# A GRU graph kernel: the statistics of a new token tile cut into three parts around the state update

### Which function is being tuned?

```python
def reference(x, adj, nodemask, ...):          # x (8, 1024, 128), adj (8, 1024, 1024)
    x = x + gnn(_layernorm(x, axis=-1), adj, nodemask, ...)
    x = x + ffn(_layernorm(x, axis=-1), ...)
    return x

def gnn(x, adj, mask, weight, w_ih, w_hh, b_ih, b_hh):
    A = (adj != 0).astype(x.dtype)
    h = x
    for l in range(weight.shape[0]):           # 5 layers
        m = jnp.einsum('bnd,de->bne', h, weight[l])
        agg = jnp.einsum('bij,bid->bjd', A, m)
        h = _gru_cell(agg, h, w_ih, w_hh, b_ih, b_hh)
    return h * mask[..., None]

def _gru_cell(m, h, w_ih, w_hh, b_ih, b_hh):
    i_r, i_z, i_n = jnp.split(m @ w_ih.T + b_ih, 3, axis=-1)
    h_r, h_z, h_n = jnp.split(h @ w_hh.T + b_hh, 3, axis=-1)
    r = sigmoid(i_r + h_r); z = sigmoid(i_z + h_z)
    n = tanh(i_n + r * h_n)
    return (1.0 - z) * n + z * h
```

### Which lines change?

In the slots with a new tile, four of the eight bn_stats stay in front of the state update, the other four go behind hT, and the eight bn_aggr go behind hT_lo. The work, its operands and the number of instructions stay the same.

```diff
--- before.py
+++ after.py
@@ -921,9 +921,12 @@
                         if not last and edge == "tail" and q < 2:
                             compare(p, l, 2 * q)
                             compare(p, l, 2 * q + 1)
-                        if edge == "" and isinstance(l, int) and not last:
+                        new_tokens = edge == "" and isinstance(l, int) and not last
+                        if new_tokens:
                             dve.wait_ge(xn_loaded[h], 16 * p + 16)
-                            token_stats(dve, KB, xn[h], stat6, mv1[h], stats_step, 4 * p + 3 + h, stats_done)
+                            dve.wait_ge(stats_done, 4 * p + 2 + h)
+                            for k in range(HK):
+                                nc.vector.bn_stats(stat6[:, k, :], xn[h][:, k, :])
                         if edge == "tail" and q == 3 and not last:
                             dve.wait_ge(x1_done, 4 * p + 2)
                             token_stats(dve, KB, xbuf[0], stat6, mv2[0], stats_step, 4 * p + 5, stats_done)
@@ -940,6 +943,10 @@
                         nc.vector.tensor_tensor(gate_z[h][:], gate_z[h][:], diff[:], ALU.mult).then_inc(zd_done, 1)
                         dve.wait_ge(zd_done, s + 1)
                         nc.vector.tensor_tensor(hT[lane][:, half(h)], cand[h][:], gate_z[h][:], ALU.add).then_inc(h_done, 1)
+                        if new_tokens:
+                            for k in range(HK, KB):
+                                ins = nc.vector.bn_stats(stat6[:, k, :], xn[h][:, k, :])
+                            ins.then_inc(stats_step, 1)
                         if last and edge == "" and not isinstance(l, int):
                             split_expert(l, q)
                         if edge == "head" and q < 2:
@@ -951,6 +958,12 @@
                             dve.wait_ge(hT_hi_done[lane], 2 * n + 2)
                             nc.vector.tensor_tensor(hT_lo[lane][:, half(h)], hT[lane][:, half(h)], exact(hT_hi[lane][:, half(h)]),
                                                     ALU.subtract).then_inc(hT_ready[lane], 1)
+                        if new_tokens:
+                            dve.wait_ge(stats_step, 4 * p + 3 + h)
+                            detach(dve)
+                            for k in range(KB):
+                                ins = nc.vector.bn_aggr(mv1[h][:, k, :], stat6[:, k, :])
+                            ins.then_inc(stats_done, 1)
 
                     def pair(p, last):
                         slot(p, 0, 2, "", last)
```

### Where does the old version spend its time?

One profiled execution on the slowest core, in us unless ns is written; L12 is line 12 of the kernel. 1 busy time (PEld: TensorE's weight loads), 2 busy tenths in 40 slices (PEclk: granted clock), 3 DMA queues, 4 the chain that ended last, 5 costly groups with the idle time before them and its releaser, 6 DMA issues. The chain is left out here.

```text
span 846.7 us, 12236 instructions
## 1 busy us (share of the span) xinstructions
PE 796.1 (94%) x3707; PEld 648.6 (77%) x3707; DVE 664.4 (78%) x1378; ACT 459.2 (54%) x706; POOL 278.9 (33%) x282
## 2 busy tenths in 40 slices
PE   5999999999999999999999999999999997999983
PEld 3777888888778888887788888888888875777762
DVE  6878776778987767789877677878776685899996
ACT  3735444576344445763444458645554343898982
POOL 2454000007773000077730000772000014376776
PEclk9999999999999999999999999999999995999997
DMA  9761223212632132125322321234323003356422
GB/s 298 266 206 69 94 71 108 99 39 69 186 118 93 68 111 87 49 68 186 118 93 68 111 79 57 60 114 149 131 99 93 19 1 118 108 161 187 125 87 63
DMA packets 61519, 91.57 MB, mean 108 GB/s; under 512 B 4578, under 2 KB 38066, under 8 KB 61490
## 3 DMA queue, kind: packets, MB, share of 16 engines
q1 hardware_dynamic: 56578, 76.51, 27.8%
q0 software_dynamic: 4032, 14.68, 5.6%
q10 hardware_dynamic: 880, 0.04, 0.1%
HBM read 74.57 MB, written 16.65 MB: 108 GB/s over the span
## 5 line engine op out<-in xcount | busy, mean ns | idle before, releaser
L466 PE MATMUL ps_agg<-a_mat,nat_hi 128*128 128x512 f32 x608 | 238.1, 392 | 1.7 <-DVE nat_lo L911 1.7
L466 PE MATMUL ps_agg<-a_mat,nat_lo 128*128 128x512 f32 x608 | 236.7, 389 | 0.0
L466 PEld LDWEIGHTS ps_agg<-a_mat,nat_hi 128*128 128x128 f32 x608 | 114.1, 188 | 26.1 <-DVE nat_lo L911 2.5
L466 PEld LDWEIGHTS ps_agg<-a_mat,nat_lo 128*128 128x128 f32 x608 | 114.2, 188 | 23.5
L724 ACT ACTIVATE hT_hi<-hT 128x512 fp32r<-128x512 f32 x62 | 39.2, 632 | 141.5 <-DVE hT L942 141.5
L126 POOL TENSOR_SCALAR rstd<-mv 128x8 f32<-128x8 f32 x12 | 4.9, 405 | 335.9 <-DVE mv L110 334.9
L900 DVE SCALAR_TENSOR_TENSOR cand<-ps_hn,bias_hh,cand 128x512 f32<-128x512 f32 x78 | 58.5, 749 | 70.1 <-ACT cand L691 69.9
L707 ACT ACTIVATE cand<-cand,bias_ih 128x512 f32<-128x512 f32 x78 | 56.6, 725 | 92.9 <-DVE cand L903 92.9
L691 ACT ACTIVATE cand<-ps_r,bias_rz 128x512 f32<-128x512 f32 x78 | 53.6, 688 | 78.8 <-PE ps_r L484 78.2
L952 DVE TENSOR_TENSOR hT_lo<-hT,hT_hi 128x512 fp32r<-128x512 f32 x62 | 47.5, 766 | 39.5 <-ACT hT_hi L724 39.5
L484 PE MATMUL ps_in<-agg_hi,w_cur 128*128 128x512 f32 x160 | 69.5, 435 | 0.0
(11 more groups left out here) (243 smaller groups left out, 1790.4 us busy)
## 6 DMA issues: line engine op xcount, KB each, us to landing
a_raw<-in_adj_dram SPq DMA_DIRECT2D x50, 512.0 KB, 3.4
w_cur<-wc_dram SPq DMA_DIRECT2D x38, 384.0 KB, 3.7
w_sel<-w_split_dram SPq DMA_DIRECT2D x32, 256.0 KB, 3.4
a_next<-in_adj_dram SPq DMA_DIRECT2D x8, 512.0 KB, 8.4
xbuf<-in_x_dram POOLq DMA_DIRECT2D x8, 512.0 KB, 5.2
w_split_dram<-a_next POOLq DMA_DIRECT2D x8, 512.0 KB, 3.7
out_dram<-res SPq DMA_DIRECT2D x16, 256.0 KB, 2.3
xn<-in_x_dram SPq DMA_DIRECT2D x7, 512.0 KB, 5.3
```

The costliest lines, as they stand in the source:

```text
L466: mm = nc.tensor.matmul(ps_agg[h][:], part[lane][:, k, :], a_mat[lane][:, k, half(h)], start=(k == 0 and part is nat_hi), stop=(k == KB - ...
```

### How long did it take before?

| | before |
|---|---|
| time, median of 3 | 848.54 us |
| profiled execution: its time / its span | 848.31 / 846.7 us |
| TensorE (PE) busy | 796.1 us, 94%, 3707 instructions |
| VectorE (DVE) busy | 664.4 us, 78% |
| ScalarE (ACT) busy | 459.2 us, 54% |
| GpSimd (POOL) busy | 278.9 us, 33% |
| granted TensorE clock, mean | 0.979 |

### What was expected?

TensorE was taken to bound the graph network, idling where VectorE brings new tokens' state late. 848.5 less 7.3 us of stalls gives 841.2; with 0.4 us left for remaining stalls, 841.6 us, range 840.3 to 844.3.

### Faster or slower?

Change in run time: -0.78%.

The changed kernel takes 842.37 us (median of 6 runs, 841.09 to 845.38) against 849.36 us for the kernel before in the same six rounds (848.48 to 850.11). The ratio is 0.9922, with a 95% interval of 0.9903 to 0.994: faster by 0.8%, some 7 us. The profiled execution of the changed kernel took 841.09 us, its span is 839.5 us against 846.7.

A forecast was written before the change was run, and what follows sets the result against it.

The forecast's parts named there:

- The sum: Graph network: stalls of 0.52 + 0.72 us in the first pair, 2.03 + 1.00 in each other two, 7.3 us together.
- idle time of TensorE in six slots: First three pairs, two slots each: TensorE idles because VectorE brings the state late, e.g. 1.87 and 0.84 us in the second.
- 0.16 us more for each stall: Matmuls shown as 0.39 us start 0.23 us apart, so each TensorE stall costs some 0.16 us above its idle figure.
- The 0.4 us that the prediction left for stalls that stay: Allowance of 0.4 us for TensorE stalls remaining after the change, added to 841.2 us.
- moving half the statistics brings the state 1.54 us sooner: VectorE before hT: statistics hold the state back 2.36 us, half the bn_stats take 0.82, so hT comes 1.54 us sooner.
- The step by which diff, gate_z and hT should be through by about 229 us: Pairs two and three: earlier VectorE work finishes ahead of GpSimd's z_fold at 229.10, so the 2.03 us stall goes whole.
- The warning for the other side: VectorE stays behind, hT_lo and nat_lo still meet GpSimd's additions, waits reappear a slot later: 851 us; chance of slower 0.02.
- The price of what was added: VectorE: four bn_stats fill a 0.76 us wait for hT_hi; aggregates delay agg_lo and cand by about 0.6 us, mostly slack.

### Why was the prediction right?

The prediction was 841.6 us, with 840.3 to 844.3 as its range; the kernel took 842.37. It took off 6.9 us from 848.5; measured against the 849.36 us of the kernel before in the same rounds, 7.0 us went.

The sum was right. It took the idle time of TensorE in six slots, 0.16 us more for each stall because matmuls overlap, and came to 7.3 us; by the starts of the matmuls these stalls were 7.29 us, and after the change none of the six is left. The graph network became 7.5 us shorter. The 0.4 us that the prediction left for stalls that stay were not needed: 0.1 us stayed in a slot.

Main cause. TensorE lost 7.3 us because VectorE brought the new state (hT) and the low parts of its tokens (nat_lo) late, and some 5.5 us of this came from two things together: eight statistics in front of the state update, and GpSimd's additions, beside which the update then ran. VectorE's diff, gate_z, hT and hT_lo, which read both inputs from SBUF, were held until about 0.55 us after an addition had ended. Taking either away removes most or all of it. With the old order kept and these additions left out, the kernel took 842.89 us (ratio 0.9918), as much as the change gives, and the six stalls fell to 1.8 us, the share of the statistics without a collision. With the additions kept and the new order, the six stalls are gone: the change takes 1.6 us of statistics from in front of the state in each of two slots in a row, which brings diff and gate_z through before the additions begin. With the additions left out as well, the new order gains only another 1.8 us on the graph network (639.4 us to 637.6).

The prediction saw both parts. It said that moving half the statistics brings the state 1.54 us sooner (1.58 measured) and that this covers the first pair, where GpSimd adds nothing; its stalls of 0.52 and 0.73 us did go. What it left out there is that VectorE had also waited 0.98 us for the load of the new tile before the first of these statistics, so the first pair's stall was not due to the statistics alone.

The step by which diff, gate_z and hT should be through by about 229 us, ahead of z_fold, was wrong in one part. It moved VectorE earlier and left GpSimd where it was. But GpSimd also gained from the shorter first pair: its norm began 0.96 us earlier, its eight normalisations took 0.2 us less, and z_fold came at 227.94 us instead of 229.10. hT, begun at 227.20, took 2.61 us and ended at 229.81, not ahead of z_fold but behind it. The transposes were due at 230.07, so the stall was avoided by 0.26 us. That no stall came of this was luck as far as the argument goes. It is not a fixed picture either: with the aggregates in front of hT_lo the same hT took 0.69 us and ended at 229.16, ahead of a z_fold at 230.01, and the kernel took as long (842.62 us).

The warning for the other side was that the waits reappear by collisions, half a microsecond longer in each of six slots, 851 us (six times a half is 3 us, so rather 851.5). It did not come true for this change, but something like it is real for a near one. With the eight bn_stats left in front and only the aggregates moved back, 0.7 us, gate_z, hT and hT_lo met the additions. The stall at hT fell from 2.03 to 1.12 us, the one at nat_lo grew from 0.99 to 1.94, TensorE's clock was granted at half for 3.3 us once in the profiled execution, and the kernel took 849.99 us against 849.67.

The price of what was added was judged rightly: four bn_stats and eight bn_aggr behind the state cost TensorE no more than that 0.1 us. Whether the aggregates stand behind or in front of hT_lo made no difference that could be measured.

### What carries over to other kernels?

When a VectorE instruction is longer in one place than its mean over the run, look at what GpSimd does at that moment, before counting the work in front of it: here, leaving out GpSimd's additions gave as much (842.89 us) as taking 1.6 us of statistics from in front of the state in each slot (842.37). Moving work by a fixed amount does not move the end by that amount while an instruction is held until another engine's ends: with the aggregates alone moved back, hT_lo ended where it had ended before, and the kernel gained nothing for 0.7 us; with 1.6 us moved it gained 7 us. Only these two amounts were tried. And shift the other engine too when the schedule gets shorter: a gain upstream moves the collision with it.

### What did the runs show of the hardware?

A held VectorE instruction ended 0.54 to 0.57 us after the GpSimd addition in its way. This was so for the two z_fold, for zsum and for the beta addition. The reverse is seen as well: in the second pair of the changed kernel zsum took 0.99 us, against 0.67 in the same place before and 0.47 in most others, when hT_lo had started just ahead of it.

A held instruction can start before z_fold is shown to start: hT by 0.74 us in the changed kernel, which is longer than the 0.69 us that it takes when nothing holds it, and gate_z by 0.11 with the aggregates alone moved back. GpSimd was then issuing the DMA that stands in front of z_fold. The issue itself does not hold VectorE: with the old order and no additions hT_lo ran beside the same issue (224.12 to 225.11 us) in 0.69 us. That an addition waiting behind the issue already holds VectorE fits both, and so does a z_fold that begins earlier than the profile shows; neither was tried by itself.

One instruction with a single SBUF input was held too. With the aggregates in front of hT_lo the comparison of 128x1024 elements into a_next, 0.68 us elsewhere, took 1.60 us beside the beta addition (233.09 to 235.49) and ended 0.55 us after it:

```profile
234.44 1.60 DVE L866 TENSOR_SCALAR a_next<-a_raw 128x1024 f32 x1
```

The page "SBUF — State Buffer" of the Trainium skill, in the same section, counts tensor_scalar among the operations that can contend in a 2-port mode; by that rule, the trace agrees here, though that the comparison ran in such a mode is not shown by itself. It says that whoever issues first keeps the ports for the whole instruction and that the other is blocked. The blocking holds for the additions. The order does not show in the trace: by the starts shown, hT came 0.74 us before z_fold in the changed kernel, and it was hT that was held. Beside GpSimd's eight short normalisations of 128x128 elements (0.8 us each), though, the same VectorE instructions took 0.66 to 0.87 us, at most some 0.2 us more than alone.
